# Four graph layers over one 4096 x 4096 matrix: layer one stores the transposed matrix in device memory, layers three and four read it back

## What was changed

Layer one writes each transposed block to `t_out` (three of four blocks on GpSimd as `t_hi + t_lo`, the fourth on ScalarE from PSUM), and SyncE stores halves of tiles in the device-memory tensor `kept`, laid out so that one partition's row of a tile is contiguous. Layers three and four load their tiles from `kept`, transposed already, and have no transposes: ScalarE copies two blocks at a time from the ring to `t_hi`/`t_hi2` (fp32r), VectorE subtracts two at a time, and the products of a round go to two PSUM banks, one for each half of the round. Layer four's denominators become matmuls with `q_all` in four 32-column groups of TensorE, on the plain float32 tile. The tails' places in the streams move, and layer four's tail takes the rectified numerator earlier (its sign is known from the denominator and the row sum), which drops two hand-overs.

```diff
@@ storage
+        t_hi2 = sb("t_hi2", [P, LAG, C], F32R)
+        t_lo2 = sb("t_lo2", [P, LAG, C], F32R)
+        kept = nc.dram_tensor("kept", [GROUPS * TILES * P, B * C], F32, kind="Internal").ap()
-        den_scaled = sb("den_scaled", [P, DBUFS, C])
-        pool_den = sb("pool_den", [P, C])
-        pool_den_s = sb("pool_den_s", [P, C])
-        den2_acc = sb("den2_acc", [P, 2, C])
+        acc_a, acc_b = t_ps[1], t_ps[2]
+        PAIRS = BLOCKS // 2
+        def kept_tile(g, k):
+            return kept[bass.ds((g * TILES + k) * P, P), :].rearrange("p (b c) -> p b c", b=B)
+
+        def pair(lower, upper, h):
+            t = (lower, upper)[h % 4 // 2]
+            return t[:, 2 * (h % 2):2 * (h % 2) + 2, :]
@@ SyncE
+            def store(g, k, half):
+
+                n = g * TILES + k
+                sp.wait_ge(half_made[half], 2 * (n + 1))
+                sp.dma_start(kept_tile(g, k)[:, 2 * half:2 * half + 2, :],
+                             t_out[:, k % 2, 2 * half:2 * half + 2, :]).then_inc(kept_out[2 * (k % 2) + half], 16)
+
+                    if storing:
+                        store(*at, 0)
...
+                    elif q == L2:
+                        sp.wait_ge(lo_ready, (TILES * GROUPS + done) * B)
+                    elif q == L3:
+                        sp.wait_ge(den_mm, GROUPS * TILES + done)
...
+                    if p in (L2, L3):
+                        sp.dma_start(ring[:, s, :, :], kept_tile(g, k)).then_inc(adj_in[s], 16)
...
+                    if storing:
+                        store(*at, 1)
@@ TensorE, layers three and four
+            def stored_body(p, g, first):
+
+                for jb in range(BLOCKS):
+                    if first:
+                        TAILS[p - 1](GROUPS - 1, jb)
+                    else:
+                        TAILS[p](g - 1, jb)
...
+                    if jb == 0 and not (p == L2 and first):
+                        pe.wait_ge(half_free, (AGG[p] - 1) * GROUPS + g)
+                    if jb == PAIRS and not (p == L2 and first):
+                        pe.wait_ge(acc_free, p * GROUPS + g)
+                    if jb % 2 == 0:
+                        pe.wait_ge(lo_ready, (AGG[p] * GROUPS + g) * BLOCKS + jb + 2)
...
+                    acc = acc_a if jb < PAIRS else acc_b
+                    start, stop = jb % PAIRS == 0, jb % PAIRS == PAIRS - 1
+                    hi, lo = pair(t_hi2, t_hi, jb // 2)[:, jb % 2, :], pair(t_lo2, t_lo, jb // 2)[:, jb % 2, :]
+                    nc.tensor.matmul(acc[:, :], src_hi[:, jb, :], hi, start=start, stop=False)
+                    nc.tensor.matmul(acc[:, :], src_lo[:, jb, :], hi, start=False, stop=False)
+                    mm = nc.tensor.matmul(acc[:, :], src_hi[:, jb, :], lo, start=False, stop=stop)
+                    if jb % 2:
+                        mm.then_inc(pair_done, 1)
+                    if p == L3 and jb % B == B - 1:
...
+                        for q in range(B):
+                            j = k * B + q
+                            last = nc.tensor.matmul(den_ps[32 * q:32 * q + 32, :], q_all[:, j:j + 1].to_broadcast([P, 32]),
+                                                    ring[:, k % SLOTS, q, :], start=k == 0, stop=k == TILES - 1)
+                        last.then_inc(den_mm, 1)
@@ ScalarE, layer one
+                    k, n = jb // B, g * TILES + jb // B
+                    act.wait_ge(t_ready, g * BLOCKS + jb + 1)
+                    if jb % B == B - 1:
+                        if not (first and k < 2):
+                            act.wait_ge(kept_out[2 * (k % 2) + 1], 16 * (g * (TILES // 2) + k // 2))
+                        nc.scalar.activation(t_out[:, k % 2, B - 1, :], t_ps[jb % LAG][:, :], ACT.Copy).then_inc(half_made[1], 1)
+                    elif not (first and k < 1):
+                        act.wait_ge(half_made[jb % B // 2], 2 * (n - 1) + 1 + (jb % B > 0))
                     nc.scalar.activation(t_hi[:, jb % LAG, :], t_ps[jb % LAG][:, :], ACT.Copy).then_inc(hi_ready, 1)
@@ ScalarE, layers three and four
+                    if jb % 2 == 0:
+                        h = jb // 2
...
+                            act.wait_ge(pair_done, ((AGG[p] - 1) * GROUPS + g) * PAIRS + h - 3)
+                        nc.scalar.activation(pair(t_hi2, t_hi, h), ring_pair(h), ACT.Copy).then_inc(hi_ready, 2)
@@ VectorE, layers three and four
+            def last_half(p, e):
+                n = (AGG[p] - 1) * GROUPS + e + 1
+                dve.wait_ge(pair_done, n * PAIRS)
+                dve.wait_ge(half_free, n)
+                nc.vector.tensor_tensor(agg_t[:, :], acc_b[:, :], half_t[:, :], ALU.add).then_inc(acc_free, 1)
+            def first_half(p, g):
+                n = (AGG[p] - 1) * GROUPS + g
+                dve.wait_ge(pair_done, n * PAIRS + PAIRS // 2)
...
+                    if jb == 28:
+                        first_half(p, g)
+                    if jb % 2 == 0:
+                        h = jb // 2
+                        dve.wait_ge(hi_ready, (AGG[p] * GROUPS + g) * BLOCKS + jb + 2)
+                        nc.vector.tensor_tensor(pair(t_lo2, t_lo, h), ring_pair(h), pair(t_hi2, t_hi, h).bitcast(F32),
+                                                ALU.subtract).then_inc(lo_ready, 2)
@@ GpSimd, layer one
+            def whole(g, jb):
+
+                k = jb // B
+                pool.wait_ge(lo_ready, g * BLOCKS + jb + 1)
+                if jb % 2 == 0 and not (isinstance(g, int) and g == 0 and k < 2):
+                    pool.wait_ge(kept_out[2 * (k % 2) + jb % B // 2], 16 * (g * (TILES // 2) + k // 2))
+                g_.tensor_tensor(t_out[:, k % 2, jb % B, :], t_hi[:, jb % LAG, :].bitcast(F32), t_lo[:, jb % LAG, :].bitcast(F32),
+                                 ALU.add).then_inc(half_made[jb % B // 2], 1)
...
+            with pool.Fori(1, GROUPS) as g:
+                for jb in range(BLOCKS):
+                    if jb == 22:
+                        tail0(g - 1, chain)
+                    if jb % B < B - 1:
+                        whole(g, jb)
@@ layer four's tail: numerator and denominator
+                    squares("ss", nodes(e0))
+                    act.wait_ge(sgn_ready, e + 1)
+                    for b in range(B):
+                        last = nc.scalar.activation(y_nat[:, b, :], nodes(e0)[:, b, :], ACT.Relu, scale=SC["sgn"][:, b:b + 1])
+                    last.then_inc(rect_made, 1)
```

More of the change, by code:

```diff
@@ L208, in adjacency_stack @@
         scaled_src = sem("scaled_src")
[L209 removed]
+        xn2_ready = sem("xn2_ready")
         block = ctx.enter_context(nc.Block())
@@ L232, in body @@
                     s, wrap = k % SLOTS, k < SLOTS
+                    storing = p == L0 and not (first and wrap) or p == L1 and first and wrap
+                    at = (g, k - SLOTS) if k >= SLOTS else ((GROUPS if p == L1 else g) - 1, k + SLOTS)
+                    if storing:
+                        store(*at, 0)
                     q = p - 1 if first and wrap else p
@@ L344, in tail3, with products @@
             def tail3(e, jb):
-                if jb == 6:
+                if jb == 5:
+                    pe.wait_ge(den_free, GROUPS + e + 1)
+                    for b in range(B):
+                        last = nc.tensor.matmul(e1[:, b:b + 1], den_s[:, b * P:(b + 1) * P], avg32[:, :], start=True, stop=True)
+                    last.then_inc(den_nat, 1)
                     pe.wait_ge(acc_free, 3 * GROUPS + e + 1)
                     transpose4(e0, lambda b: agg_t[:, b * P:(b + 1) * P]).then_inc(v_nat, 1)
[L348 to L354, removed]
-            TAILS = {L0: tail0, L1: tail1, L2: tail2, L3: tail3}
[L358 to L363, removed]
+            TAILS = {L0: tail0, L1: tail1, L2: tail2, L3: tail3}
+            def products(g, jb):
+                pe.wait_ge(lo_ready, g * BLOCKS + jb + 1)
+                if jb == 0 and not isinstance(g, int):
+                    pe.wait_ge(acc_free, g)
                 if jb % B == 0 and (jb == BLOCKS - LAG or isinstance(g, int) and g == 0):
-                    pe.wait_ge(src_ready, AGG[p] * GROUPS + jb // B + 1)
+                    pe.wait_ge(src_ready, jb // B + 1)
                 b = jb % LAG
@@ L400, in body @@
                     return
+                if p in (L2, L3):
+                    stored_body(p, g, first)
+                    return
                 for jb in range(BLOCKS):
                     if first:
[L403 to L417, removed]
-                    else:
-                        TAILS[p](g - 1, jb)
@@ L420, in body @@
-                    if p == L2 and jb == (20 if first else LAG):
-                        pe.wait_ge(self_ready, g + 1)
-                        transpose4(e1, lambda b: tmp[:, b, :]).then_inc(self_ps, 1)
+                        if jb == WEIGHTS_AT:
+                            weights()
+                        if jb in H0_AT:
+                            k = H0_AT.index(jb)
+                            pe.wait_ge(ln_done, k + 1)
```

(50 more changed lines are left out.)

274 lines of the change are left out of this document (125 added, 149 removed).

## The program it belongs to

```python
# layer 0 (called layer one in the text)
agg = adj @ h;  msg = relu(agg @ W_msg.T + b_msg);  x = x + gru_cell(msg, h)
# layer 1 (layer two)
H = h @ weight.T
Tau = adj.T * exp(max(0.2 * C, C))            # C = alpha_src[None, :] + alpha_dst[:, None]
x = x + (adj.T * (Tau / sum(Tau, axis=1))) @ H
# layer 2 (layer three)
adj_hat = adj + eye;  d = (sum(adj_hat, 1) + 1e-8) ** -0.5
x = x + relu((d[:, None] * adj_hat * d[None, :]) @ h @ weight)
# layer 3 (layer four): hyperbolic
XW = mobius_matvec(W, h);  gamma = 2 / max(1 - sum(XW * XW), EPS)
nominator = adj @ (gamma * XW)
denominator = clamp_abs(adj @ (gamma - 1))
m = mobius_scalar_mul(0.5, nominator / denominator)
AXW = mobius_scalar_mul(adj.sum(-1), m)
x = x + expmap0(relu(logmap0(AXW)))
```

## Where the time went without the edit

| | |
|---|---|
| time, median of 3 runs | 1427.65 us (1427.62 to 1427.75) |
| the profiled execution's span | 1424.5 us |
| matrix read | 4 x 67 MB, one queue |

### Profiler output for the unedited kernel

How to read it: one execution, slowest core, us unless ns; L and a number is a source line. 1 busy time by engine, 2 the same in 40 slices (tenths; PEclk the granted TensorE clock), 3 DMA queues, 4 the chain that set the end, 5 groups by cost and what they waited for, 6 DMA issues and landing times.

```text
span 1424.5 us, 24968 instructions
## 1 busy us (share of the span) xinstructions
PE 1332.2 (94%) x7212; PEld 955.0 (67%) x7212; DVE 1076.8 (76%) x1850; ACT 839.9 (59%) x1917; POOL 519.5 (36%) x907
## 2 busy tenths in 40 slices
PE   5999999999999999999999999999989888898882
PEld 4887778777733333333378888888868777787771
DVE  6666567655799999999656666666678888888882
ACT  3655555555656655553166666666766666676662
POOL 3200000000023333335833333334576565555664
PEclk9999999999999999999999999999999999999996
DMA  8555565555556666666566666666646555655530
GB/s 284 177 178 180 174 193 187 183 173 177 177 178 213 228 213 228 212 220 218 177 207 209 211 216 219 210 216 218 211 148 208 173 195 177 213 184 182 187 117 15
DMA packets 146258, 273.71 MB, mean 192 GB/s; under 512 B 5680, under 2 KB 15152, under 8 KB 146224
## 3 DMA queue, kind: packets, MB, share of 16 engines
q1 hardware_dynamic: 139392, 270.55, 59.1%
q10 hardware_dynamic: 6832, 2.76, 0.7%
HBM read 271.19 MB, written 2.10 MB: 192 GB/s over the span
## 4 chain that ended last, share of the span: by engine, by line
PE 30%; POOLq 10%; issue 6%; DVE 3%; POOL 2%; ACT 1%; DVEq 0%; ACTq 0%
PE t_ps L436 10%; POOLq L875 10%; PE acc_ps L368 6%; PE acc_ps L370 5%; PE acc_ps L369 5%; DVE t_lo L821 1%; ACT t_hi L639 1%; DVE h_new L764 1%; PE e L276 1%; POOL src_lo L895 1%; PE acc_ps L389 1%; PE e L353 1%; PE e L352 0%; DVE den_acc L820 0%; PE e L341 0%
## 5 line engine op out<-in xcount | busy, mean ns | idle before, releaser
L821 DVE TENSOR_TENSOR t_lo<-t_ps,t_hi 128x512 fp32r<-128x512 f32 x768 | 513.5, 686 | 258.1 <-ACT t_hi L639 254.7
L639 ACT ACTIVATE t_hi<-t_ps 128x512 fp32r<-128x512 f32 x768 | 448.9, 597 | 291.1 <-PE t_ps L436 288.0
L436 PE MATMUL t_ps<-ident,ring 128*128 128x128 f32 x3072 | 469.7, 277 | 8.5 <-DMA ring<-in_adj_dram 8.5
L436 PEld LDWEIGHTS t_ps<-ident,ring 128*128 128x128 f32 x3072 | 390.7, 143 | 113.3 <-issue 13.6
L368 PE MATMUL acc_ps<-t_hi,src_hi 128*128 128x512 f32 x768 | 386.5, 503 | 43.8 <-DVE t_lo L821 38.6
L370 PE MATMUL acc_ps<-t_lo,src_hi 128*128 128x512 f32 x768 | 307.1, 400 | 0.0
L369 PE MATMUL acc_ps<-t_hi,src_lo 128*128 128x512 f32 x768 | 306.6, 399 | 0.0
L389 PE MATMUL acc_ps<-att_p,nat_a 128*128 128x512 f32 x512 | 239.4, 606 | 7.8 <-POOL att_p L1056 5.5
L389 PEld LDWEIGHTS acc_ps<-att_p,nat_a 128*128 128x128 f32 x512 | 91.1, 189 | 149.4 <-issue 128.8
L368 PEld LDWEIGHTS acc_ps<-t_hi,src_hi 128*128 128x128 f32 x768 | 149.0, 194 | 61.2 <-DVE t_lo L821 53.5
L370 PEld LDWEIGHTS acc_ps<-t_lo,src_hi 128*128 128x128 f32 x768 | 147.1, 192 | 36.0
(11 more groups left out here) (161 smaller groups left out, 1122.0 us busy)
## 6 DMA issues: line engine op xcount, KB each, us to landing
ring<-in_adj_dram SPq DMA_DIRECT2D x256, 1024.0 KB, 5.4
x_all<-in_x_dram SPq DMA_DIRECT2D x8, 256.0 KB, 8.7
out_dram<-x_new ACTq DMA_DIRECT2D x8, 256.0 KB, 2.6
w_nat<-in_L_gnn_W_ih_dram ACTq DMA_DIRECT2D x1, 192.0 KB, 5.0
w_nat<-in_L_gnn_W_hh_dram ACTq DMA_DIRECT2D x1, 192.0 KB, 6.8
w_nat<-in_L_gnn_W_msg_dram ACTq DMA_DIRECT2D x1, 64.0 KB, 3.5
w_nat<-in_L_gnn_weight_dram ACTq DMA_DIRECT2D x1, 64.0 KB, 7.3
w_gcn_s<-in_L_gnn_weight_dram ACTq DMA_DIRECT2D x1, 64.0 KB, 5.5
```

The costliest lines, as they stand in the source:

```text
L436: last = nc.tensor.transpose(t_ps[jb % LAG][:, b * P:(b + 1) * P], ring[:, (jb // B) % SLOTS, b, (jb % B) * P:(jb % B + 1) * P], ident[:, :])
L639: nc.scalar.activation(t_hi[:, jb % LAG, :], t_ps[jb % LAG][:, :], ACT.Copy).then_inc(hi_ready, 1)
L821: nc.vector.tensor_tensor(t_lo[:, jb % LAG, :], t_ps[jb % LAG][:, :], t_hi[:, jb % LAG, :].bitcast(F32), ALU.subtract).then_inc(lo_ready, 1)
```

## Timing with the edit

Run time went up by 0.69%.

The changed kernel takes 1436.34 us (median of 4, 1432.87 to 1440.15) against 1427.63 us before (median of 4 here): ratio 1.0069, 95% interval 1.0057 to 1.008. It is slightly slower; 1220 us was predicted. The profiled execution spans 1433.6 us against 1424.5 us.

What follows compares the result with a forecast made beforehand. Engine busy times and loads, 24 to 27 us, were taken to bound rounds of layers three and four, with waits 28.5 and 28 us; 1427.7 - 75 - 123 - 20 + 10 gave about 1220 us, between 1175 and 1285.

Steps and rivals of the forecast that it cites:

- 28.5 and 28 us: Rounds of layers three and four without transposes, waits between limits included; gains of 75 us and 123 us over seven rounds each.
- Layers three and four, the busiest engine: In layers three and four all limits (TensorE, ScalarE, VectorE, loads) were put at 24 to 27 us a round.
- 22 us of subtractions and 4 to 8 us of tail: VectorE's work per round in layers three and four: 32 subtractions, at most 22 us, plus an estimated tail.
- The 20 us of the two first rounds: The first rounds of layers three and four were to give another 20 us together.
- Layer one, the DMA bound: Layer one's loads plus stores: 16.8 MB a round, 44 us at 380 GB/s, just within its 45.7 us round.
- no more than 189 GB/s: Strongest way to slower: layer one's loads and stores together at 189 GB/s, 89 us a round, about 1555 us; slower 0.02.
- Layer one, 10 us for collisions: Allowance of 10 us added to the total for collisions in layer one.
- 31 us of a round: GpSimd's adds of three blocks in four in layer one, at 1.29 us each, were held to fit within the round.
- 0.97 for faster: Chance given that the whole kernel gets faster; within 0.2% had 0.01, slower 0.02.

## Looking back

### Why the prediction was wrong

**Main cause.** It was taken that without the transposes a round of layers three and four (32 blocks of the matrix, then a tail of per-node work that runs inside the next round) lasts as long as its busiest engine, 24 to 27 us, plus a little: 28.5 and 28 us. The kernel took 1436.3 us instead of 1220 us mainly because that step failed. After the change the rounds are 40.1 us (39.2 before) and 39.25 us (45.6 before): hand-overs between the engines in the tail stop all of them, and in layer four TensorE also has more work than was counted. Over seven rounds that is 81 and 79 us of the 216 us that are missing; 43 us more lie in layer one. What stops the engines:

- *ScalarE's waits for TensorE.* Before, TensorE led with the transposes and ScalarE followed, and in layer three not one of its tail steps waited for TensorE. Now ScalarE touches a tile first, then VectorE, then TensorE. A wait of ScalarE at block 16 for a result that TensorE gives at its block 15 lets the whole line run dry. Three such steps cost 13 us of waits a round in layer three, and there no engine was above 75% busy.
- *GpSimd's scalar chain.* It now ends at a Tanh on ScalarE at the end of the round, which waits 1.7 us a round for it in layer three and 4.7 us in layer four. And its 128x4 operations take 0.42 us instead of 0.20 us, since VectorE subtracts with both operands in SBUF.

The runs show both and how they go together. With VectorE's subtraction reading PSUM, GpSimd's operations were back at 0.20 us and the kernel took 1397.6 us; with the chains cut to their hand-overs, which leaves out most of the scalar work, 1375.9 us; with the chains cut and ScalarE's waits standing 3 to 10 blocks later 1305.3 us, rounds of 30.5 and 33.4 us; with the waits later but the chains whole 1450.9 us, where the Tanh in layer three waited up to 4.9 us for the chain. So 131 us come back when both go, and neither alone gives more than 60 us. In layer three of the kernel as it stands the waits for TensorE are the larger of the two: the PSUM operand took 12 us a round off GpSimd's busy time, and the rounds fell by 2 us.

The Trainium skill's page "SBUF — State Buffer", section "Who interferes with whom", says that a VectorE instruction with two SBUF inputs contends with a GpSimd instruction that reads SBUF, and that the port pair the two engines share is an exclusive lock. This case's traces agree: four operations of GpSimd took 1.22 us before and 3.29 us beside such subtractions, and one took a mean of 0.20 us again when the subtraction read PSUM.

**Layers three and four, the busiest engine.** The prediction's own terms did not add up to 24 to 27 us: 22 us of subtractions and 4 to 8 us of tail give VectorE 26 to 30 us. In layer four the denominators were taken off VectorE, ScalarE and GpSimd, and their matmuls on TensorE were put at nothing. With both limits loosened TensorE was 99% busy in that layer, and the round of 33.4 us is its own work: about 22 us of products, 8 us of denominators, the rest in the tail. So 28 us was out of reach there. In the kernel as it stands the same work fills 34 of 39.25 us. Layer four's rounds still won 38 us over six rounds, the one large gain; how much of it comes from the transposes and how much from the denominators' sums was not separated. In layer three, whose round was 30.5 us against the 28.5 us forecast, TensorE was 88% busy, and what remains, ScalarE's waits of up to 2.5 us for TensorE among it, was not taken apart.

**The 20 us of the two first rounds.** The stretch with layer three's first round shortened by 7.9 us, the one with layer four's by 0.5 us.

**Layer one, the DMA bound.** It was feared most that loads and stores together would move no more than 189 GB/s, and 44 us of a round were reckoned at 380 GB/s. They passed at 331 GB/s with the DMA engines 97% busy, and without the stores the kernel took 1440.5 us, no less. So in the kernel as it stands the full DMA engines were not the limit.

**Layer one, 10 us for collisions.** It was 53 us. This term was mis-sized because GpSimd's adds were held to fit beside the rest by their busy time, 31 us of a round. They make a VectorE step of the GRU with all operands in SBUF 1.56 us instead of 0.68 us and `h_new` late, and TensorE, which has no slack there, waits: with the adds cut to 4 columns rounds fell from 50.5 to 48.4 us and the kernel took 1415.5 us. With the stores gone as well it was 46.2 us a round and 1390.8 us, against 45.6 us a round before the change. The two hide each other: without the stores alone a round took 50.9 us, so the stores cost nothing while the adds stood and 2.2 us once they were cut; the adds cost 2.1 us with the stores and 4.7 us without. The stores' cost most likely comes by ScalarE's wait of up to 3.3 us for a buffer that is still being stored. Of the adds' 2.1 us, how much is the reciprocal root queued behind an add and how much the slower VectorE steps was not separated.

**The chances.** 0.97 for faster rested on sums of busy time alone; no rival in the prediction was about the order of engines or the tail.

### What to carry to other kernels

When a change turns round which engine touches a tile first, go through every wait of the engine that now leads: a result of the last engine, asked for at nearly the same place, empties the line. Standing 3 to 10 blocks later was worth 70.6 us here, but only where no long chain hung behind it. A sum of busy times bounds a round from below only, and it must hold the work that is moved on the engine that receives it, too (here 8 us of denominators a round on TensorE); follow one tail from its first result to the step that lets the next round start, and compare that length with the round. When work moves to GpSimd, or VectorE's operand moves from PSUM to SBUF, take the operations on the other of the two as longer, and try two cuts together before calling either harmless.

### What the runs showed of the hardware

- GpSimd and VectorE hold each other up, both ways: 128x4 operations went from 0.20 to 0.42 us beside 1.24 us subtractions from SBUF, to 0.31 us beside the same subtractions in halves, and stayed at 0.20 us beside 0.69 us subtractions with a PSUM operand; a 128x512 subtraction of VectorE with both operands in SBUF took 0.68 us with GpSimd's adds cut and 1.56 us beside its 1.30 us adds, while its subtraction with a PSUM operand stayed at 0.69 us.
- A DMA share of 0.97 did not mean that the DMA engines set the time: at 0.52 the rounds were as long (50.5 and 50.9 us). With GpSimd's adds cut it was different: rounds of 48.4 us at a share of 1.00 and 46.2 us at 0.55.
- A short idle stretch of TensorE costs twice. The windows of one round of layer one after the change: TensorE waits 2.4 us for `h_new`, and in the 3.7 us behind it the granted clock is 0.59, near the lower of its two levels (1.2 of 2.4 GHz); the four transposes of `h_new` then span 1.11 us, where four others of the same round span 0.60 us. The stops of layer three show it on the whole: TensorE is busy for 75% of 40.1 us, 29.9 us, at a mean of 0.95, and for 88% of 30.5 us, 26.7 us, at 1.00, with the same matmuls in a round.

```profile
318.80:321.30 2.50, 0.08 (x2) 0.01 (x1) 2.46 (x6) 0.85 (x2) 1.12 (x1) 0.92 1.01 381
321.30:325.00 3.70, 3.70 (x14) 3.16 (x15) 1.73 (x3) 0.37 (x1) 3.00 (x3) 0.59 1.03 411
```
